# A two-layer-norm attention and expert kernel: batch 0's chain to x2 moved up a step, its division ahead of VectorE's last maximum

## The chip, the core and the metric

The kernel runs on one core of a Trainium2 chip. The metric is the device time of one execution in microseconds. A core has five engines that each work through their own queue in order: TensorE (PE, with PEld for its weight loads), VectorE (DVE), ScalarE (ACT), GpSimd (POOL) and SyncE (SP), which here only issues transfers. Engines wait for each other through semaphores.

## What is computed

One decoder layer on x of 2 batches x 256 rows x 128, in three parts, each followed by a layer norm of the sum with its input. The reference, cut to what matters:

```
x = layernorm(x + flipped rows of x where a router's score is in the upper half)
q, k, v = x Wq + bq, ctx Wk + bk, ctx Wv + bv        # 16 heads of 8, 256 queries, 512 keys
x = layernorm(x + softmax(q k' / sqrt(8)) v  Wo + bo)   # this result is called x2
shared = expert(x2, shared weights)
prob = sigmoid(x2 Wr + rb); cw = prob where it is one of the two largest of 8, else 0
x = layernorm(x2 + shared + sum over e of cw[e] * expert(x2, e))
expert(x) = (silu(x Wg) * (x Wu)) Wd                 # 128 -> 256 -> 128
```

All 8 experts and the shared one are computed for all rows, 9 per batch.

## The kernel before

Every engine's program is written out by hand as a loop over steps. Attention has 32 units (each is two heads of one batch at one half of the keys) and is a pipeline over steps n = 0 to 39:

- TensorE computes the **scores** of step n (L1029, `scores(n)`, n up to 31) into one of two `ring` buffers. VectorE takes their row **maxima** from there (L879). GpSimd splits these into two parts (L358, L359), and every fourth step TensorE brings them, transposed, into the queries (`max_rows`, L1072 and L1075, in steps 5, 9, ... 33), which ScalarE copies to `q_max` (L507).
- With them TensorE computes the **transposed scores** of unit n - 7 (`scores_t`, L1063): four matmuls on 32 of the array's rows, two for each of two `e_bank` buffers. ScalarE takes their exponentials into `probs` (L516, `exps`).
- In step n TensorE multiplies one half of the unit's `probs` by V (`p_v`, L1091), eight matmul passes on 32 of its columns, into `o_bank`. Every eight steps ScalarE copies `o_bank` to `o_sb` (`copy_o`, L525): in its steps 17, 25 and 33, and after its loop.

The three `e_bank` buffers go round in the order of use. `e_ring()` lists all uses of steps 0 to 39, and whoever takes the next buffer (`take_slot`) waits until the use three places earlier has been emptied.

When batch 0's attention is done (the first 16 units, by step 24 and `copy_o(1)`), its **chain to x2** runs under the steps of batch 1. `CHAIN_AT[0]` says in which steps TensorE does its five links: `outputs_transposed` (oT, L1111), `rows_transposed` (hT, L1119), `attn_out` (L1128), `x2_transposed` (x2T, L1139, with one filler matmul, L929, ahead of it) and `router` (L1149). oT, hT, x2T and router stand at the end of a step, behind `p_v`; `attn_out` stands right behind `scores_t`, ahead of `max_rows`. VectorE works between the links: `divide` (L753 and L760, the softmax's division, giving `h_rows`), `copy_ht` (L777, giving `ht`), `attn_out` (L768 and the statistics), `normalize` (L644, giving x2), `split_x2t` (L782 to L786) and `add_router_bias` (L797). The power of the variance is GpSimd's (L312). On VectorE these stand behind all 32 maxima.

Each expert f (0 to 17) is `up("gate", f)` and `up("up", f)` on TensorE, six matmuls of 128 x 256 each (L1167) into the `ring` buffers that the scores have left; tanh on ScalarE (L544); silu and the product on VectorE (L821, L829); and `down(f)` on TensorE (L1184). `EARLY_UP` puts gate and up of experts 0 and 1 into steps 36 to 39. From step 40 on each step does gate and up of expert f + 2 and down of expert f. Gate 0 waits for all maxima, for x2T's parts and, on the weights' side, for their split. Gate f + 2 waits for silu f, since it overwrites its bank. ScalarE's `exp_logits(0)` (L538) stands behind its 40 steps, and VectorE's ranking of the experts, `route(0)` (L803 to L815), behind the product of expert 0 and ahead of silu of expert 1.

Of the kernel before, what the change touches and what calls it, by code (L numbers as in the profile page):

```python
# [35 lines left out]
E_BANKS = 3  # L36
FIRST_EXPERT = UNITS + PV_LAG

EARLY_UP = {36: (("gate", 0),), 37: (("up", 0),), 38: (("gate", 1),), 39: (("up", 1),)}
STEPS = FIRST_EXPERT + B * FFNS  # L40

LATE = 3
# [2 lines left out]
def max_step(g):  # L45
    return 4 * g + 5
# [16 lines left out]


CHAIN = ("oT", "hT", "attn", "x2T", "router")
CHAIN_AT = ((31, 32, 33, 35, 37), tuple(FIRST_EXPERT + f for f in (1, 2, 3, 5, 6)))


def e_ring():

    slots = []
    for n in range(FIRST_EXPERT):
        if unit_of(n) is not None:
            slots += [("half", unit_of(n), 0), ("half", unit_of(n), 1)]
        slots += SIDE.get(n, ())
        slots += [("attn", 0)] if n == CHAIN_AT[0][2] else []
        slots += [("max", g) for g in range(B * SETS) if max_step(g) == n]
        slots += [(kind, 0) for kind, at in zip(CHAIN, CHAIN_AT[0]) if at == n and kind != "attn"]
    return slots
# [13 lines left out]
def decoder_layer(nc, x_rows, x_flip, row_router, ctx_t, wq_bq, wk_bk, wv, wo_wr, bv_bo_br, w_gate, w_up, w_down, out):  # L93
    ctx = ExitStack()
    with ctx:
# [184 lines left out]
        def _(pool):  # L280
# [113 lines left out]
            for f in range(B * FFNS):  # L394
                b, e = divmod(f, FFNS)
                if f == CHAIN_AT[1][2] + 1 - FIRST_EXPERT:
                    power(3, TT).then_inc(rstd_ready, 1)
# [14 lines left out]
        def _(act):  # L412
# [165 lines left out]
            for n in range(FIRST_EXPERT):  # L578
                if n in (17, 25, 33):
                    copy_o((n - 17) // 8)  # L580
                if unit_of(n) is not None:
                    exps(unit_of(n))
                for item in SIDE.get(n, ()):
                    if item[0] == "x1T":
                        copy_x1t(1)
                    elif item[0] == "q1":
                        copy_q(1)
                    else:
                        empty(item)
                if n == max(V1_AT) + 1:  # L590
                    v_of(1)
                if n == 37:
                    tanh_of(0)
                for g in range(B * SETS):
                    if n == max_step(g):
                        q_max_of(g)
# [3 lines left out]
            for f in range(B * FFNS):  # L600
                n = FIRST_EXPERT + f
# [15 lines left out]
        def _(dve):  # L617
# [132 lines left out]
            def divide(b):  # L750

                src = chain_src("oT", b)[:, :].rearrange("p (t q x) -> p t q x", t=TT, x=32)
                link(nc.vector.reciprocal(inv_den[:, :, :, :], src[:, :, :, 16:32:8].rearrange("p t q a -> p t a q")))  # L753
                if b == 1:

                    dve.wait_ge(slot_full, SLOT_OF[("hT", 0)] + 1)
                for t in range(TT):
                    own = src[:, t, :, 0:16].rearrange("p q (a k) -> p a q k", a=2)
                    inv = inv_den[:, t, :, :].unsqueeze(3).to_broadcast([P, 2, 8, DH])
                    last = nc.vector.tensor_tensor(h_rows[:, t, :].rearrange("p (a q k) -> p a q k", a=2, k=DH), own, inv, ALU.mult)  # L760
                last.then_inc(h_ready, 1)
                dve.wait_ge(h_ready, b + 1)
# [113 lines left out]
            for n in range(STEPS_ATT):  # L876
                g, t, jp = n // 4, n // 2 % 2, n % 2
                dve.wait_ge(scores_full, n + 1)
                nc.vector.tensor_reduce(neg_max[:, g, t, 2 * jp:2 * jp + 2], ring[n % 2][:, :, :], AX.X,  # L879
                                        ALU.max, negate=True).then_inc(maxima, 1)  # L880
                if n == STATS_1:
                    dve.wait_ge(residual_ready, 1)
                    statistics_of(pre_ln, TT)
                    variance_of(TT)
            divide(0)
            dve.wait_ge(ld["bv"], 16)
            copy_ht()
            attn_out(0)
# [8 lines left out]
            for f in range(B * FFNS):  # L897

                n = FIRST_EXPERT + f
# [25 lines left out]
        def _(pe):  # L925
# [227 lines left out]
            def up(part, f):  # L1153
                b, e = divmod(f, FFNS)
                if f == 0 and part == "gate":
                    pe.wait_ge(w_lo, 2 * FFNS)
                    pe.wait_ge(maxima, STEPS_ATT)
                pe.wait_ge(x2t_hi_ready, b + 1)
                hi, lo, dst, full, used = {"gate": (wg_hi, wg_lo, g_bank, g_full, silu_done),
                                           "up": (wu_hi, wu_lo, u_bank, u_full, hidden_ready)}[part]  # L1160
                if f >= 2:
                    pe.wait_ge(used, f - 1)
                for c in range(IC):
                    for k, (w, x) in enumerate(((hi, x2t_hi), (lo, x2t_hi), (hi, x2t_lo))):
                        if k == 2:
                            pe.wait_ge(x2t_split, b + 1)
                        last = nc.tensor.matmul(dst[f % 2][:, T * c:T * c + T], w[:, e, P * c:P * c + P], x[:, b, :],  # L1167
                                                start=(k == 0), stop=(k == 2))
                last.then_inc(full, 1)
# [37 lines left out]
            for n in range(STEPS):  # L1207
                if n == 0:

                    scores(0)  # L1210
                    scores(1)
                elif 1 < n < STEPS_ATT:
                    scores(n)
                if unit_of(n) is not None:
                    scores_t(unit_of(n))
                for item in SIDE.get(n, ()):
                    side(n, item)
                if n in V1_AT:
                    v_proj(1, V1_AT[n])
                if n == CHAIN_AT[0][2]:  # L1220

                    attn_out(0)
                for g in range(B * SETS):
                    if n == max_step(g):
                        max_rows(g)
                if n == FIRST_EXPERT - 1:
                    for part in EARLY_UP[n]:
                        up(*part)
                v = n - PV_LAG
                if 0 <= v < UNITS and v % 2:  # L1230
                    p_v(v // 2, 0)
                if 2 <= v <= UNITS and v % 2 == 0:
                    p_v(v // 2 - 1, 1)
                if n < FIRST_EXPERT:
                    for kind, at in zip(chain, CHAIN_AT[0]):
                        if n == at and kind is not attn_out:
                            kind(0)
                if n in EARLY_UP and n < FIRST_EXPERT - 1:
                    for part in EARLY_UP[n]:
                        up(*part)  # L1240
                if n >= FIRST_EXPERT:
                    f = n - FIRST_EXPERT
                    if f + 2 < B * FFNS:
                        up("gate", f + 2)
                        up("up", f + 2)
                    down(f)
                    for kind, at in zip(chain, CHAIN_AT[1]):
                        if n == at:
                            kind(1)
# [39 lines left out]
```

## Time and profile before

| what | value |
|---|---|
| median of 3 runs | 119.72 us (119.37 to 119.89) |
| the profiled execution | 119.45 us |
| its span, first to last instruction | 117.7 us |
| TensorE busy | 109.5 us (93%) |
| VectorE busy | 91.5 us (78%) |
| ScalarE busy | 73.4 us (62%) |
| GpSimd busy | 51.2 us (44%) |
| the chain that ended last, TensorE's share | 79% |
| attention, to the last pv | about 71.4 us |

Times in the rows further on are microseconds from the span's start. Ends of matmuls are modelled, so one matmul's row reaches past the start of the next; what a group costs is read from start to start. Units of time in rows that give a mean are ns.

### The profile page before, as it was taken

Reading aid. Unit: us, or ns where it says so; the run is one execution under the profiler, and the core shown is the slowest. Engines: PE = TensorE matmul, PEld = TensorE weight load, DVE = VectorE, ACT = ScalarE, POOL = GpSimd, SP = SyncE. Lnnn points to the kernel's source line nnn. Section 1 sums busy time; section 2 is a strip of 40 time slices with the busy share of each in tenths; the row PEclk is TensorE's granted clock in tenths of the full one; section 3 lists DMA queues with packets and bytes.
Section 4 is the critical chain, followed back from the end, with each engine's and each line's share of the span. In section 5 each row is a group of like instructions: output and inputs, shape, how many; then the busy total and the mean of one; then the engine's idle time right before and its main releaser. Section 6 shows DMA issues by size and latency. Waiting matters only on the chain.

```text
span 117.7 us, 2649 instructions
## 1 busy us (share of the span) xinstructions
PE 109.5 (93%) x960; PEld 82.9 (70%) x960; DVE 91.5 (78%) x194; ACT 73.4 (62%) x161; POOL 51.2 (44%) x105
## 2 busy tenths in 40 slices
PE   5988899999999999999999999999999999999920
PEld 5945555765565455555555778999999999999910
DVE  6499999788879898898755177776986899956672
ACT  0967587697989898998867645346564435546200
POOL 7852173549997765959111000222542206322211
PEclk9999999999999999999999999999999999999995
DMA  1847799000000000000000000000000000100001
GB/s 34 246 165 251 194 408 398 9 0 0 0 6 6 0 0 6 0 0 6 0 0 0 0 6 0 0 0 0 0 6 0 3 3 6 45 0 0 6 0 45
DMA packets 2877, 5.43 MB, mean 46 GB/s; under 512 B 432, under 2 KB 2224, under 8 KB 2480
## 3 DMA queue, kind: packets, MB, share of 16 engines
q1 hardware_dynamic: 2000, 4.40, 10.8%
q10 hardware_dynamic: 864, 0.85, 2.2%
q8 instruction: 8, 0.13, 0.4%
q14 instruction: 5, 0.04, 0.1%
HBM read 4.99 MB, written 0.26 MB: 45 GB/s over the span
## 4 chain that ended last, share of the span: by engine, by line
PE 79%; DVE 6%; issue 5%; DMA 4%; ACT 2%; POOLq 1%; POOL 1%; DVEq 0%
PE ring L1167 21%; PE o_bank L1091 15%; PE e_bank L1184 11%; PE ring L1029 9%; PE e_bank L1063 8%; DMA x_sb<-x_rows_dram 4%; PE e_bank L946 2%; PE e_bank L1072 2%; PE e_bank L951 2%; DVE junk L680 1%; PE e_bank L947 1%; PE e_bank L1075 1%; PE e_bank L1128 1%; PE e_bank L1111 1%; PE e_bank L1149 1%
## 5 line engine op out<-in xcount | busy, mean ns | idle before, releaser
L879 DVE TENSOR_REDUCE neg_max<-ring 128x2 f32<-128x1024 f32 x32 | 38.0, 1221 | 4.3 <-PE ring L1029 4.1
L516 ACT ACTIVATE probs<-e_bank 128x512 f32<-128x512 f32 x64 | 34.3, 597 | 7.6 <-PE e_bank L1063 7.1
L409 POOL TENSOR_TENSOR x<-x,scaled 128x256 f32<-128x256 f32 x14 | 10.4, 743 | 30.3 <-ACT scaled L560 17.9
L1091 PE MATMUL o_bank<-probs,v_aug 128*32 128x256 f32 x256 | 20.2, 391 | 0.0
L1063 PE MATMUL e_bank<-q_max,k_band 32*128 32x256 f32 x128 | 19.0, 326 | 0.1
L1184 PE MATMUL e_bank<-wd_sb,ctx_sb 128*128 128x128 f32 x140 | 18.3, 274 | 0.0
L1184 PEld LDWEIGHTS e_bank<-wd_sb,ctx_sb 128*128 128x128 f32 x140 | 17.0, 191 | 0.0
L821 DVE SCALAR_TENSOR_TENSOR silu<-tanh_sb,ring 128x512 f32<-128x512 f32 x18 | 12.3, 685 | 4.7 <-ACT tanh_sb L544 4.4
L1029 PE MATMUL ring<-k_band,q_band 32*128 32x512 f32 x64 | 15.5, 493 | 0.3 <-ACT k_band L451 0.2
L829 DVE TENSOR_TENSOR ctx_sb<-ring,silu 128x512 f32<-128x512 f32 x18 | 12.4, 691 | 3.6 <-PE e_bank L1184 3.2
L560 ACT ACTIVATE scaled<-e_bank,weight 128x128 f32<-128x128 f32 x24 | 7.5, 366 | 11.8 <-PE e_bank L1184 11.8
L1063 PEld LDWEIGHTS e_bank<-q_max,k_band 32*128 32x128 f32 x128 | 12.7, 183 | 2.1 <-ACT q_max L507 0.8
L1029 PEld LDWEIGHTS ring<-k_band,q_band 32*128 32x128 f32 x64 | 5.8, 181 | 11.7 <-issue 10.4
L544 ACT ACTIVATE tanh_sb<-ring 128x512 f32<-128x512 f32 x18 | 10.8, 602 | 4.6 <-PE ring L1167 4.1
L1167 PE MATMUL ring<-x2t_hi,wg_hi 128*128 128x256 f32 x36 | 11.6, 323 | 0.0
L1167 PE MATMUL ring<-x2t_hi,wu_hi 128*128 128x256 f32 x36 | 10.2, 283 | 0.0
L1167 PE MATMUL ring<-x2t_hi,wu_lo 128*128 128x256 f32 x36 | 10.1, 279 | 0.0
L1167 PE MATMUL ring<-x2t_lo,wu_hi 128*128 128x256 f32 x36 | 10.0, 279 | 0.0
L1167 PE MATMUL ring<-x2t_hi,wg_lo 128*128 128x256 f32 x36 | 10.0, 279 | 0.0
L1167 PE MATMUL ring<-x2t_lo,wg_hi 128*128 128x256 f32 x36 | 10.0, 279 | 0.0
L312 POOL TENSOR_TENSOR rstd<-var_eps,neg_half 128x2 f32<-128x2 f32 x5 | 3.6, 713 | 14.0 <-DVE var_eps L638 9.3
L1091 PEld LDWEIGHTS o_bank<-probs,v_aug 128*32 128x32 f32 x256 | 5.1, 108 | 4.1 <-ACT probs L516 0.9
(166 smaller groups left out, 198.2 us busy)
## 6 DMA issues: line engine op xcount, KB each, us to landing
wg_sb<-w_gate_dram SPq DMA_DIRECT2D x1, 1152.0 KB, 5.0
wu_sb<-w_up_dram SPq DMA_DIRECT2D x1, 1152.0 KB, 8.3
wd_sb<-w_down_dram SPq DMA_DIRECT2D x1, 1152.0 KB, 10.6
ctx_sb<-ctx_t_dram ACTq DMA_DIRECT2D x2, 256.0 KB, 5.5
flip_sb<-x_flip_dram SPq DMA_DIRECT2D x2, 128.0 KB, 5.2
x_sb<-x_rows_dram ACTq DMA_DIRECT2D x1, 128.0 KB, 4.6
x_sb<-x_rows_dram SPq DMA_DIRECT2D x1, 128.0 KB, 5.2
out_dram<-x SPq DMA_DIRECT2D x1, 128.0 KB, 1.8
```

What stands on the lines that cost most here:

```text
L409: nc.gpsimd.tensor_tensor(x2_b, x2_b, scaled[:, m % 2, :], ALU.add).then_inc(added, 1)
L516: nc.scalar.activation(probs[:, w % 3, 2 * jp + half, :, :], src[:, :].rearrange("p (c t) -> p c t", c=2), ACT.Exp, scale=SCALE).then_inc( ...
L544: nc.scalar.activation(tanh_sb[:, f % 2, :], g_bank[f % 2], ACT.Tanh, scale=0.5).then_inc(tanh_done, 1)
L560: last = nc.scalar.activation(scaled[:, m % 2, D * t:D * t + D], y[:, D * t:D * t + D], ACT.Copy, scale=weight[:, b, t, e - 1:e])
L821: nc.vector.scalar_tensor_tensor(out=silu2[:, f % 2, :], in0=tanh_sb[:, f % 2, :], scalar=1.0, in1=g_bank[f % 2], op0=ALU.add, op1=ALU.mul ...
L829: nc.vector.tensor_tensor(hidden[:, f % 2, :, :].rearrange("p c t -> p (c t)"), u_bank[f % 2], silu2[:, f % 2, :], ALU.mult).then_inc(hidd ...
L879: nc.vector.tensor_reduce(neg_max[:, g, t, 2 * jp:2 * jp + 2], ring[n % 2][:, :, :], AX.X, ALU.max, negate=True).then_inc(maxima, 1)
L1029: last = nc.tensor.matmul(dst[:, jj, :], q_band[band, b, s, P * t:P * t + P], k_band[band, b, s, :], start=True, stop=True, tile_position= ...
L1063: last = nc.tensor.matmul(dst[:, T * cc:T * cc + T], k_band[band, b, s, P * c:P * c + P], q_max[band, g % 2, :], start=True, stop=True, ti ...
L1091: last = nc.tensor.matmul(o_bank[32 * j:32 * j + 32, 0:T], v_aug[:, b, 2 * cp + cc, 4 * I_OF[s] + j, :], probs[:, w % 3, j, cc, :], start= ...
L1167: last = nc.tensor.matmul(dst[f % 2][:, T * c:T * c + T], w[:, e, P * c:P * c + P], x[:, b, :], start=(k == 0), stop=(k == 2))
L1184: last = nc.tensor.matmul(rows_of(f, t), hidden[:, f % 2, c, P * t:P * t + P], wd_sb[:, e, c, :], start=(c == 0), stop=(c == IC - 1))
```

## The change

The links of batch 0's chain go from steps 31, 32, 33, 35 and 37 to 30, 31, 32, 34 and 36. VectorE's `divide(0)` goes from behind the 32 maxima to behind maximum 30, so that one maximum, that of step 31, follows it. The early gate and up products go from steps 36 to 39 to steps 35 to 38. Up 1 stood ahead of `p_v` in step 39 by a rule of its own, which is gone; in step 38 it now stands behind `p_v`. ScalarE's `tanh_of(0)` goes from its step 37 to 36. The order of the `e_bank` uses follows.

```diff
-EARLY_UP = {36: (("gate", 0),), 37: (("up", 0),), 38: (("gate", 1),), 39: (("up", 1),)}
+EARLY_UP = {35: (("gate", 0),), 36: (("up", 0),), 37: (("gate", 1),), 38: (("up", 1),)}
-CHAIN_AT = ((31, 32, 33, 35, 37), tuple(FIRST_EXPERT + f for f in (1, 2, 3, 5, 6)))
+CHAIN_AT = ((30, 31, 32, 34, 36), tuple(FIRST_EXPERT + f for f in (1, 2, 3, 5, 6)))
@@ ScalarE
-                if n == 37:
+                if n == 36:
                     tanh_of(0)
@@ VectorE
                 nc.vector.tensor_reduce(neg_max[:, g, t, 2 * jp:2 * jp + 2], ring[n % 2][:, :, :], AX.X,
                                         ALU.max, negate=True).then_inc(maxima, 1)
+                if n == CHAIN_AT[0][0]:
+                    divide(0)
                 if n == STATS_1:
...
-            divide(0)
             dve.wait_ge(ld["bv"], 16)
             copy_ht()
@@ TensorE
-                if n == FIRST_EXPERT - 1:
-                    for part in EARLY_UP[n]:
-                        up(*part)
...
-                if n in EARLY_UP and n < FIRST_EXPERT - 1:
+                if n in EARLY_UP:
                     for part in EARLY_UP[n]:
                         up(*part)
```

The file is one line longer at L881 and so the lines behind it are one higher after the change (L1063 is L1064), to L1226.

VectorE at the end of the maxima, before. The `ring` rows are maxima, `inv_den` and `h_rows` are the division, `ht` is the copy of hT:

```order
L879 TENSOR_REDUCE neg_max<-ring 128x2 x29
L753 RECIPROCAL inv_den<-e_bank 128x32
L760 TENSOR_TENSOR h_rows<-e_bank,inv_den 128x128 x2
L777 TENSOR_SCALAR ht<-e_bank,bv_sb 128x256
L768 TENSOR_TENSOR pre_ln<-e_bank,x_bo 128x256
```

and after the change:

```order
L879 TENSOR_REDUCE neg_max<-ring 128x2 x28
L753 RECIPROCAL inv_den<-e_bank 128x32
L760 TENSOR_TENSOR h_rows<-e_bank,inv_den 128x128 x2
L879 TENSOR_REDUCE neg_max<-ring 128x2
L777 TENSOR_SCALAR ht<-e_bank,bv_sb 128x256
L768 TENSOR_TENSOR pre_ln<-e_bank,x_bo 128x256
```

One maximum now stands between `h_rows` and `ht`.

TensorE from the scores of step 31 to the end of step 33, before. L1063 is st, L1091 is pv, L1111 oT, L1119 hT, L1128 the attention output, L1072 and L1075 the transposed maxima:

```order
L1029 MATMUL ring<-k_band,q_band 128x512 x2
L1063 MATMUL e_bank<-q_max,k_band 128x256 x4
L1091 MATMUL o_bank<-probs,v_aug 32x256 x4
L1111 MATMUL e_bank<-ident,o_sb 128x128 x4
L1063 MATMUL e_bank<-q_max,k_band 128x256 x4
L1091 MATMUL o_bank<-probs,v_aug 32x256 x4
L1119 MATMUL e_bank<-ident,h_rows 128x128 x2
L1063 MATMUL e_bank<-q_max,k_band 128x256 x4
L1128 MATMUL e_bank<-wor_sb,ht 128x128 x2
L1072 MATMUL e_bank<-q_band,ident_r 128x256
L1075 MATMUL e_bank<-ident_r,max_wide 128x128 x2
L1091 MATMUL o_bank<-probs,v_aug 32x256 x4
```

and after the change (from oT, now at the end of step 30):

```order
L1112 MATMUL e_bank<-ident,o_sb 128x128 x4
L1030 MATMUL ring<-k_band,q_band 128x512 x2
L1064 MATMUL e_bank<-q_max,k_band 128x256 x4
L1092 MATMUL o_bank<-probs,v_aug 32x256 x4
L1120 MATMUL e_bank<-ident,h_rows 128x128 x2
L1064 MATMUL e_bank<-q_max,k_band 128x256 x4
L1129 MATMUL e_bank<-wor_sb,ht 128x128 x2
L1092 MATMUL o_bank<-probs,v_aug 32x256 x4
L1064 MATMUL e_bank<-q_max,k_band 128x256 x4
L1073 MATMUL e_bank<-q_band,ident_r 128x256
L1076 MATMUL e_bank<-ident_r,max_wide 128x128 x2
L1092 MATMUL o_bank<-probs,v_aug 32x256 x4
```

oT is now ahead of the scores of step 31. One st stands between hT and the attention output, as before; a pv and an st now stand between the attention output and the transposed maxima, which followed it directly.

The third place is TensorE at gate 1 and up 1 (the last of gate 1 and the first of up 1 are shown). Before:

```order
L1167 MATMUL ring<-x2t_hi,wg_lo 128x256
L1167 MATMUL ring<-x2t_lo,wg_hi 128x256
L1167 MATMUL ring<-x2t_hi,wu_hi 128x256
L1167 MATMUL ring<-x2t_hi,wu_lo 128x256
L1167 MATMUL ring<-x2t_lo,wu_hi 128x256
```

and after the change:

```order
L1168 MATMUL ring<-x2t_hi,wg_lo 128x256
L1168 MATMUL ring<-x2t_lo,wg_hi 128x256
L1064 MATMUL e_bank<-q_max,k_band 128x256 x4
L1092 MATMUL o_bank<-probs,v_aug 32x256 x4
L1168 MATMUL ring<-x2t_hi,wu_hi 128x256
L1168 MATMUL ring<-x2t_hi,wu_lo 128x256
```

The last st and the pv behind it now stand between the two products.

## Rows read from the trace of the kernel before

**Rows 1.** The page: busy shares; costliest groups, with xcount, busy us, mean ns, idle before

```profile
PE 109.5 (93%) x960; PEld 82.9 (70%) x960; DVE 91.5 (78%) x194; ACT 73.4 (62%) x161; POOL 51.2 (44%) x105
...
L821 DVE SCALAR_TENSOR_TENSOR silu<-tanh_sb,ring 128x512 f32<-128x512 f32 x18 | 12.3, 685 | 4.7 <-ACT tanh_sb L544 4.4
...
L544 ACT ACTIVATE tanh_sb<-ring 128x512 f32<-128x512 f32 x18 | 10.8, 602 | 4.6 <-PE ring L1167 4.1
```

**Rows 2.** The chain that ended last, from 50 us: start, us, what

```profile
58.61 0.49 DVE ht L777
```

**Rows 3.** Timeline of PE, steps 31 to 33: start, us, instruction, xcount, idle before

```profile
55.25 0.50 PE L1029 MATMUL ring<-k_band,q_band 32*128 32x512 f32 x2
...
56.29 0.65 PE L1111 MATMUL e_bank<-ident,o_sb 128*128 128x128 f32 x4
56.88 0.65 PE L1063 MATMUL e_bank<-q_max,k_band 32*128 32x256 f32 x4
57.46 0.64 PE L1091 MATMUL o_bank<-probs,v_aug 128*32 128x256 f32 x8
58.03 0.44 PE L1119 MATMUL e_bank<-ident,h_rows 128*128 128x128 f32 x2
58.40 0.64 PE L1063 MATMUL e_bank<-q_max,k_band 32*128 32x256 f32 x4
59.24 0.68 PE L1128 MATMUL e_bank<-wor_sb,ht 128*128 128x128 f32 x4 [0.20 <-DVE ht L777]
```

**Rows 4.** Timeline of PE from step 35 on

```profile
61.72 0.68 PE L1063 MATMUL e_bank<-q_max,k_band 32*128 32x256 f32 x4
62.39 0.64 PE L1091 MATMUL o_bank<-probs,v_aug 128*32 128x256 f32 x8
...
64.59 0.39 PE L1167 MATMUL ring<-x2t_hi,wg_hi 128*128 128x256 f32 x1
...
65.50 0.51 PE L1063 MATMUL e_bank<-q_max,k_band 32*128 32x256 f32 x4
...
67.86 0.51 PE L1063 MATMUL e_bank<-q_max,k_band 32*128 32x256 f32 x4
...
68.86 0.38 PE L1167 MATMUL ring<-x2t_hi,wg_hi 128*128 128x256 f32 x1
...
70.42 1.07 PE L1091 MATMUL o_bank<-probs,v_aug 128*32 128x256 f32 x16
71.42 0.39 PE L1167 MATMUL ring<-x2t_hi,wg_hi 128*128 128x256 f32 x1
...
73.75 0.36 PE L1167 MATMUL ring<-x2t_hi,wg_hi 128*128 128x256 f32 x1
...
76.14 0.60 PE L1111 MATMUL e_bank<-ident,o_sb 128*128 128x128 f32 x4
...
76.50 0.36 PE L1167 MATMUL ring<-x2t_hi,wg_hi 128*128 128x256 f32 x1
```

**Rows 5.** Timeline of DVE from maximum 30 on

```profile
54.54 2.48 DVE L879 TENSOR_REDUCE neg_max<-ring 128x2 f32<-128x1024 f32 x2 [0.30 <-PE ring L1029]
56.99 0.36 DVE L753 RECIPROCAL inv_den<-e_bank 128x32 f32<-128x32 f32 x1
57.38 0.49 DVE L760 TENSOR_TENSOR h_rows<-e_bank,inv_den 128x128 f32<-128x128 f32 x2
58.61 0.48 DVE L777 TENSOR_SCALAR ht<-e_bank,bv_sb 128x256 f32<-128x256 f32 x1 [0.74 <-PE e_bank L1119]
...
62.23 0.60 DVE L644 TENSOR_SCALAR x<-pre_ln,moments,rstd 128x128 f32<-128x128 f32 x2 [0.84 <-POOL rstd L312]
...
71.82 0.17 DVE L815 TENSOR_TENSOR weight<-prob,top 128x16 f32<-128x16 f32 x1
```

**Rows 6.** Timeline of ACT: the last exponentials

```profile
68.39 1.09 ACT L516 ACTIVATE probs<-e_bank 128x512 f32<-128x512 f32 x2 [0.72 <-PE e_bank L1063]
```

**Rows 7.** Window 55:60.2: us, busy us of PE, PEld, DVE, ACT, POOL; granted clock, DMA

```profile
55.00:60.20 5.20, 5.00 (x55) 3.04 (x51) 3.53 (x7) 4.19 (x9) 1.31 (x4) 1.00 0.01 3
```

## The prediction

> **What bounds the kernel now.** I read the busy shares first. TensorE is busy for 109.5 of 117.7 us [rows 1], so a change that only reorders its work pays through two things: TensorE's stalls, and what a group of matmuls costs in one neighbourhood or another. The chain of waits for the stretch around the change then shows one piece that is not TensorE's: VectorE's copy of hT into `ht`, 0.49 us [rows 2]. All of batch 0's way to x2 runs under attention steps that TensorE has to do anyway, so it is late only where TensorE meets it too soon.
>
> TensorE's timeline gives the steps [rows 3, 4]. "St" is a step's transposed scores (L1063), "pv" its product with V (L1091). The reader should take starts, not durations, as overlapped matmuls read too long: what a group costs is the next group's start less its own. An undisturbed st and pv together take 1.00 us (67.86 to 68.86) [rows 4], pv alone 0.57 (57.46 to 58.03) [rows 3], so st is 0.43. Three sts around the chain cost more: 0.58 in step 32 (56.88 to 57.46), 0.84 in step 33 (58.40 to 59.24), where the attention output (L1128) stands waiting for `ht` [rows 3], and 0.67 in step 35 (61.72 to 62.39) [rows 4], where the second half waits until ScalarE has emptied a bank. Over three times 0.43 that is 0.80 us, all that a better order could win here.
>
> VectorE's timeline shows why `ht` is late: maxima 30 and 31 run back to back from 54.54 for 2.48 us, and the reciprocal starts at 56.99, as the last maximum ends [rows 5].
>
> **The change, part by part.** Nothing is added or dropped but places in four queues.
>
> *Output transposes to step 30, division ahead of maximum 31.* oT starts where step 31 began, at 55.25 [rows 3], and ends 0.65 later (the row at 56.29 [rows 3]), at 55.91. Maximum 30 ends at about 55.78 (54.54 + 1.24) [rows 5], so the reciprocal starts at 55.95. From the reciprocal's start to the end of h_rows is 0.88 us (56.99 to 57.38 + 0.49) [rows 5]: h_rows is ready at 56.83. TensorE does step 31 in the same total as before and reaches hT at 56.88; from the end of `ht` to the matmul that waits for it is 0.15 us (58.61 + 0.48 = 59.09 [rows 5], 59.24 [rows 3]), so hT starts at 56.98. Term: **+0.1 us**.
>
> *Then the last maximum.* It now stands between h_rows and `ht` on VectorE's queue. Its scores are long there, so it runs from 56.86 for 1.24 us, to 58.10. hT itself is ready at about 57.42 (56.98 + 0.44 of its row [rows 3]), so `ht` waits for the maximum, not for TensorE. It runs from 58.12 to 58.60, and the attention output starts at 58.75. Before it was 59.24: the chain is 0.5 us earlier, not a step.
>
> *The attention output to step 32.* hT ends on TensorE at 57.35 (0.37, 58.03 to 58.40 [rows 3]). One st stands between it and the attention output, as before (then step 33's, now step 32's), but `ht` comes a maximum later behind h_rows. So this st lasts from 57.35 to 58.75, 1.40 us for 0.43 of work. That is a stall of 0.97 us, where before it was 0.41. Of the other sts, step 33's should be undisturbed, as ScalarE catches up during the stall; one of the next still waits for a bank, since the copy of o (which now follows step 32's late pv), two exponentials and q_max queue up on ScalarE. I take 0.62 for it: near the 0.67 of rows 4, a little less because the stall leaves ScalarE less backlog; its bounds are 0.43 and 0.84. Sum of the sts of steps 32 to 35: before 0.58 + 0.84 + 0.43 + 0.67 = 2.52; after 1.40 + 0.43 + 0.62 + 0.43 = 2.88. Term: **+0.36 us** (bounds +0.17 and +0.58).
>
> *Two groups come apart.* The attention output stood right ahead of the transposed maxima (L1072), gate 1 right ahead of up 1. Now a pv or st is between each pair. The same work costs more alone: four transposes take 0.59 between band-shaped matmuls (56.29 to 56.88) [rows 3] and 0.36 among full-array ones (76.14 to 76.50) [rows 4]; gate 0 alone takes 0.91 (64.59 to 65.50), gate 1 and up 1 together 1.56 (68.86 to 70.42), so 0.26 less than twice 0.91 [rows 4]. Each separation costs about 0.2 us. Term: **+0.4 us** (bounds 0, if the gap can hide behind a stall, and +0.5). The Trainium skill (TensorEngine Tiling (Array Packing), Key Properties) says that a change of tiling mode, unlike a change of tile, drains the engine. By that rule two more groups standing alone are two more drains, and no order of the rest can hide them; if a change of mode were free, the sum would be 0.4 lower. The rows at 56.29 and 76.14 side with the rule.
>
> *Products a step earlier.* Gate 0 needs x2T's two parts. The attention output is 0.5 us earlier and x2 follows it by 3.59 us (59.24 to 62.23 + 0.60 [rows 3, 5]), so x2 is ready at 62.34, while TensorE comes to its transposes only after 62.9. No wait. Gate 0 waits for maximum 31 too, long past. The early products are work that is done somewhere in any case, so their place gains nothing while TensorE has no idle time at steps 36 to 39, and there it has none.
>
> *GpSimd.* Its split of the last maxima starts when maximum 31 ends, 1.1 us later than before, at 58.1. TensorE asks for it in step 33, past 60. Cost nothing, covered by steps 32 and 33.
>
> *ScalarE.* tanh of expert 0 moves ahead of the exponentials of step 37. That step carries the router, up 0 and 1.00 us of attention, which covers 1.1 of exponentials [rows 6] and 0.6 of tanh [rows 1]. Cost nothing, covered by up 0; with the cover gone it would be 0.6.
>
> *Last exponentials.* Before, gate 1 and up 1 lay between pv of step 38 and pv of step 39; now only up 1. The last exponentials end 1.62 us after their st starts (67.86 to 68.39 + 1.09) [rows 4, 6]. St, pv and up 1 (0.43 + 0.57 + 0.85) give 1.85. So it just fits, with 0.2 us to spare; cost 0, at most +0.1 if up 1 is short.
>
> Sum: 0.1 + 0.36 + 0.4 = about **+0.86 us**. The profiled execution took 119.45 us, 1.75 outside its span; it becomes 120.3. The median of the runs shown is 119.72, 0.27 above it, and becomes 120.6. I predict 120.5. A measurement of this kernel can tell about 0.5% from no change, 0.6 us.
>
> **Rivals.**
>
> *A. The stall shows, the separations don't* (or stall and serial st come out smaller). For it: the attention output now comes right behind a stall, in which the array is empty anyway. Against: gate 1 and up 1 stand in a full stretch. +0.3 to +0.55: 119.9 to 120.2, no change that can be told. Chance 0.27.
>
> *B. `ht` doesn't wait for the maximum.* If hT is already there when VectorE reaches the end of h_rows, or VectorE starts the copy under the maximum's tail, there is no stall: st of step 32 costs 0.6, the sum of the sts falls to 2.1, and with +0.1 and +0.4 the result is about even; with the separations free too it is -0.4, 119.3. It decides at 58.0: `ht` must be done then, and maximum 31 alone lasts until 58.1. Queue order speaks against it. Chance 0.06, nearly half of it faster.
>
> *C. The router's ranking comes late.* e_neg stands behind the last exponentials on ScalarE, and those move from st at 67.86 to 69.5, some 1.65 us. The ranking on VectorE, which ended at 71.99 [rows 5], then ends at 73.6, and silu of expert 1 (0.69 [rows 1]) behind it at 74.3. Gate 3 overwrites that bank; it stood at 73.75 [rows 4] and comes now at 74.6. So 0.3 us of slack are left. If the exponentials are 0.3 later still, each further us is paid in full: 120.8 to 121.3. Chance 0.08.
>
> *D. TensorE's clock falls in the stretch with the stall.* Transposes, one st and a stall of 1 us follow each other from 56.9 to 58.8. Against it: before, the same transposes and a stall of 0.41 lay between 55.0 and 60.2, TensorE was busy for 5.00 of those 5.20 us, and the granted clock was 1.00 throughout [rows 7]. For it to happen, a stall of 0.97 in place of 0.41 would have to be what tips it. At 1.2 GHz the 3 us of matmuls that follow would take up to twice as long: 121.5 to 123.5. Chance 0.02. The Trainium skill (TensorE: Matmul & The Clock Gate, Part 4: PE-mode transpose) states that transposes do not count as busy for the clock as other matmuls do, which would make oT and hT beside the stall worse than their time; the clock of 1.00 across both of them here does not bear that out.
>
> **How the numbers follow.** My forecast (+0.6 to +1.2 with the bounds of its terms, 120.2 to 120.9) has 0.57. Slower by over 0.5%: forecast's 0.55, C, D and a little of A: 0.66. Within 0.5%: most of A, B's even part and the forecast's low edge: 0.30. Faster: 0.04. The range reaches down to A and most of B's even result and up into C: 119.6 to 121.2; D and the faster part of B are left out.
>
> **What would show it.** In the profile after: VectorE goes reciprocal, h_rows, maximum, `ht`, with `ht` ending near 58.6; the attention output starts near 58.75, with a gap of 0.7 us or more ahead of it on TensorE that `ht` ends; a copy of o on ScalarE near 60; gate 1 and up 1 each cost 0.85 to 0.9; the pv of step 40 ends 0.8 to 0.9 us after 71.42 [rows 4], and from there to the end nothing differs. I am wrong if the attention output starts under 0.3 us after its st, if x2's transposes or gate 0 wait, or if the distance from the last pv to the end changes.

## The result and the profile after

| | before | after |
|---|---|---|
| median of 6 runs | 119.56 us | 120.35 us (120.11 to 121.64) |
| ratio, 95% interval | | 1.0074, 1.0039 to 1.0109 |
| span of the profiled execution | 117.7 us | 118.7 us |
| from the scores of step 30 to gate 2 | 54.01 to 71.42: 17.41 us | 54.13 to 72.37: 18.24 us |

The change makes the kernel 0.7% slower. A second set of runs gave 1.0071 (1.0036 to 1.0106). Ratios compare fast executions alone; in the slow ones, which most of these kernels have now and then, the granted clock was lower on average. Of the 1.0 us between the two spans, 0.83 lies in the stretch of the last line, 0.12 ahead of it and 0.05 behind it. The stretch reaches from the scores of step 30, the last thing that the change leaves alone, to gate 2, the first that is again in its old place. I call it **the stretch** further on, and compare it because what lies ahead of it varies between executions: the scores of step 30 start at 53.80 to 54.45 us in the profiles of the kernels below (56.57 in one whose clock fell early), while the change's stretch came out as 18.24 us and, in its second profile, 18.26.

The page's engine row after, against [rows 1]: TensorE's busy time grew by only 0.7 us, and its number of instructions is the same.

```profile
PE 110.2 (93%) x960; PEld 83.1 (70%) x960; DVE 91.7 (77%) x194; ACT 73.4 (62%) x161; POOL 51.3 (43%) x105
```

VectorE's timeline after, against [rows 5] (start, us, instruction, count, idle before and who ended it):

```profile
54.67 1.23 DVE L879 TENSOR_REDUCE neg_max<-ring 128x2 f32<-128x1024 f32 x1 [0.31 <-PE ring L1030]
56.06 0.36 DVE L753 RECIPROCAL inv_den<-e_bank 128x32 f32<-128x32 f32 x1 [0.17 <-PE e_bank L1112]
56.46 0.49 DVE L760 TENSOR_TENSOR h_rows<-e_bank,inv_den 128x128 f32<-128x128 f32 x2
56.98 1.23 DVE L879 TENSOR_REDUCE neg_max<-ring 128x2 f32<-128x1024 f32 x1
58.12 0.48 DVE L777 TENSOR_SCALAR ht<-e_bank,bv_sb 128x256 f32<-128x256 f32 x1
```

The reciprocal is 0.93 us earlier, but `ht` only 0.49. There is no idle time ahead of `ht`: hT had been computed since about 57.5 (57.09 + 0.41, the first line of hT below), and `ht` stood in the queue behind the maximum. TensorE's timeline after, the same columns, against [rows 3, 4]:

```profile
55.37 0.66 PE L1112 MATMUL e_bank<-ident,o_sb 128*128 128x128 f32 x4
...
56.40 0.64 PE L1092 MATMUL o_bank<-probs,v_aug 128*32 128x256 f32 x8
57.09 0.41 PE L1120 MATMUL e_bank<-ident,h_rows 128*128 128x128 f32 x2
57.43 0.81 PE L1064 MATMUL e_bank<-q_max,k_band 32*128 32x256 f32 x4
58.74 0.68 PE L1129 MATMUL e_bank<-wor_sb,ht 128*128 128x128 f32 x4 [0.51 <-DVE ht L777]
59.35 0.64 PE L1092 MATMUL o_bank<-probs,v_aug 128*32 128x256 f32 x8
...
61.41 0.74 PE L1064 MATMUL e_bank<-q_max,k_band 32*128 32x256 f32 x4
62.08 0.64 PE L1092 MATMUL o_bank<-probs,v_aug 128*32 128x256 f32 x8
...
68.55 0.39 PE L1168 MATMUL ring<-x2t_hi,wg_hi 128*128 128x256 f32 x1
...
69.46 0.50 PE L1064 MATMUL e_bank<-q_max,k_band 32*128 32x256 f32 x4
69.89 0.64 PE L1092 MATMUL o_bank<-probs,v_aug 128*32 128x256 f32 x8
70.46 0.39 PE L1168 MATMUL ring<-x2t_hi,wu_hi 128*128 128x256 f32 x1
...
71.37 1.07 PE L1092 MATMUL o_bank<-probs,v_aug 128*32 128x256 f32 x16
72.37 0.38 PE L1168 MATMUL ring<-x2t_hi,wg_hi 128*128 128x256 f32 x1
```

Read by starts: st ahead of the attention output takes 1.31 us (57.43 to 58.74), the row's own idle of 0.51 being only the part that the modelled ends leave over. The attention output alone takes 0.61, gate 1 and up 1 take 0.91 each. ScalarE's copy of o starts at 60.06, near the 60 of the forecast; GpSimd splits the last maxima from 58.27 to 58.76, well before TensorE brings them at 60.36. Behind 72.37 nothing differs that matters: to the end of the span it is 46.3 us in both.

### The profile page after: what moved, and what is told of

The parts are those of the page before. It is cut to its first block, busy times and chain, and to the rows that moved or that the text cites. A ratio compares the mean times of both kernels' runs of the same rounds, so it can differ in the third digit from the quotient of the medians.

```text
span 118.7 us, 2650 instructions
## 1 busy us (share of the span) xinstructions
PE 110.2 (93%) x960; PEld 83.1 (70%) x960; DVE 91.7 (77%) x194; ACT 73.4 (62%) x161; POOL 51.3 (43%) x105
## 4 chain that ended last, share of the span: by engine, by line
PE 78%; DVE 6%; issue 6%; DMA 4%; ACT 2%; POOL 1%; POOLq 1%; SPq 0%; DVEq 0%
PE ring L1168 21%; PE o_bank L1092 15%; PE e_bank L1185 11%; PE ring L1030 8%; PE e_bank L1064 7%; DMA flip_sb<-x_flip_dram 4%; PE e_bank L1073 2%; PE e_bank L947 2%; PE e_bank L952 2%; DVE junk L680 1%; PE e_bank L948 1%; PE e_bank L1076 1%; PE e_bank L1129 1%; PE e_bank L1112 1%; PE e_bank L1150 1%
## 5 line engine op out<-in xcount | busy, mean ns | idle before, releaser
L1064 PE MATMUL e_bank<-q_max,k_band 32*128 32x256 f32 x128 | 18.9, 326 | 0.1
L560 ACT ACTIVATE scaled<-e_bank,weight 128x128 f32<-128x128 f32 x24 | 7.5, 365 | 11.8 <-PE e_bank L1185 11.8
L1064 PEld LDWEIGHTS e_bank<-q_max,k_band 32*128 32x128 f32 x128 | 12.7, 183 | 2.1 <-ACT probs L516 0.6
```

The lines of the kernel that those rows point to most:

```text
L560: last = nc.scalar.activation(scaled[:, m % 2, D * t:D * t + D], y[:, D * t:D * t + D], ACT.Copy, scale=weight[:, b, t, e - 1:e])
L1064: last = nc.tensor.matmul(dst[:, T * cc:T * cc + T], k_band[band, b, s, P * c:P * c + P], q_max[band, g % 2, :], start=True, stop=True, ti ...
```

## The experiments

For each kernel, the stretch of its profiled execution against the 17.41 us of before, in us, and the ratio of its runs to before with the interval. The change's ratio is that of its second set of runs.

| edit | stretch | ratio (95%) |
|---|---|---|
| the change | +0.83 | 1.0071 (1.0036 to 1.0106) |
| change, `ht` ahead of maximum 31 | +0.34 | 1.0043 (1.0019 to 1.0066) |
| change, gate 1 with up 1 in step 38 | +0.86 | 1.0069 (1.0052 to 1.0085) |
| change, products in steps 36 to 39 | +0.96 | 1.0098 (1.0060 to 1.0137) |
| change, attention output in 33 | +0.74 | 1.0051 (1.0025 to 1.0077) |
| change, division behind all maxima | +11.8 | 1.1020 (1.0979 to 1.1062) |
| the same, its stall filled | +1.90 | 1.0165 (1.0121 to 1.0209) |
| before, oT, hT and division early | +0.25 | 1.0029 (1.0016 to 1.0043) |
| the same, attention output behind pv 32 | +0.18 | 1.0011 (0.9989 to 1.0033) |
| before, one more product apart | +0.15 | 1.0019 (0.9988 to 1.0051) |

The stretch and the ratio (times 119.5 us) agree to within 0.25 us everywhere but in the sixth row, where they differ by 0.4. None of the ten beats the kernel before; for two of them (the last and the last but one) the interval includes 1. Each stretch is one profile, so differences below 0.1 us between kernels are not shown by the runs' ratios and rest on the rows alone.

**`ht` ahead of the last maximum.** The edit to the change, on VectorE:

```diff
                 if n == CHAIN_AT[0][0]:
                     divide(0)
+                    dve.wait_ge(ld["bv"], 16)
+                    copy_ht()
...
-            dve.wait_ge(ld["bv"], 16)
-            copy_ht()
             attn_out(0)
```

> The change, but with VectorE's copy of hT into ht also ahead of its last maximum (order: division, ht, maximum 31). My theory (the largest term is the stall ahead of the attention output, because ht stands behind maximum 31): ht starts as hT is ready, at about 57.6, the attention output starts near 58.2 instead of 58.74, the transposed scores ahead of it take 0.7 to 0.8 us instead of 1.31, and the kernel is 0.5 to 0.6 us faster than the change: 0.3 us slower than before, ratio 1.002 to 1.004. The last maximum ends near 59.3 and its parts near 59.9, just when TensorE wants them. Rival (the stall is only where lost time shows, and the loss comes from the products standing apart and from the early places): the attention output starts earlier, but TensorE waits as long at the transposed maxima or at x2's transposes, and the ratio stays at 1.007.

VectorE and TensorE of this run:

```profile
57.48 0.48 DVE L777 TENSOR_SCALAR ht<-e_bank,bv_sb 128x256 f32<-128x256 f32 x1 [0.70 <-PE e_bank L1120]
57.88 1.21 DVE L879 TENSOR_REDUCE neg_max<-ring 128x2 f32<-128x1024 f32 x1
```

```profile
57.27 0.81 PE L1064 MATMUL e_bank<-q_max,k_band 32*128 32x256 f32 x4
58.11 0.57 PE L1129 MATMUL e_bank<-wor_sb,ht 128*128 128x128 f32 x3
```

Now `ht` waits for TensorE, and the st is 0.84 us instead of 1.31. The stretch falls by 0.49, the ratio from 1.0071 to 1.0043. By the rows the maximum ahead of `ht` is worth 0.5 us of the 0.83; the ratios say 0.3 us, and their intervals overlap, so they alone don't tell the two kernels apart. The late maximum costs nobody anything: the transposed maxima follow their st by 0.44 us (59.29 to 59.73). It is slightly less than I expected (0.5 to 0.6 us, ratio 1.002 to 1.004), and 0.84 is exactly what step 33 showed in the kernel before: it is the way hT, `ht`, attention output with one st to cover it. The +0.34 that is left is 0.12 for the wait for h_rows and 0.44 for the groups standing apart, less 0.14 by which the four sts are shorter than before (2.38 for 2.52), and some hundredths elsewhere.

**Gate 1 with up 1.** The edit to the change:

```diff
-EARLY_UP = {35: (("gate", 0),), 36: (("up", 0),), 37: (("gate", 1),), 38: (("up", 1),)}
+EARLY_UP = {35: (("gate", 0),), 36: (("up", 0),), 38: (("gate", 1), ("up", 1))}
```

> The change, but with gate 1 moved from step 37 to step 38, right ahead of up 1. Theory (a full-array group that stands alone between the band-shaped ones costs 0.2 us more): gate 1 and up 1 take 1.56 to 1.6 us together instead of 0.91 + 0.91, and the last product with V ends 0.2 to 0.25 us earlier than in the change; ratio to before 1.005. Rival (standing alone costs nothing, the 0.2 us is a different spacing of the same work): the pair takes as long as before the edit in sum with what follows, and the ratio stays at 1.007.

TensorE's timeline, step 38 of this run:

```profile
68.30 0.74 PE L1064 MATMUL e_bank<-q_max,k_band 32*128 32x256 f32 x4
68.97 0.64 PE L1092 MATMUL o_bank<-probs,v_aug 128*32 128x256 f32 x8
69.54 0.39 PE L1168 MATMUL ring<-x2t_hi,wg_hi 128*128 128x256 f32 x1
```

The pair takes 1.61 us (69.54 to 71.15, its pv), 0.21 less than apart, as the theory says. But the time didn't move (1.0069 where the theory wanted 1.005 and the rival 1.007): the st of step 38, 0.43 in the change, is 0.67 now (68.30 to 68.97). Without gate 1 in front of it, it comes 1.00 us after the st of step 37 (67.30 to 68.30) where it came 1.91 us after it (67.55 to 69.46), before ScalarE, whose two exponentials of a step take 1.09 us [rows 6], has emptied a bank. A group that stands alone costs 0.2 us and, where ScalarE is behind, gives 0.24 back as cover. My term was right in its size and wrong in its sum.

**Products back in 36 to 39**, chain and division as in the change:

```diff
-EARLY_UP = {35: (("gate", 0),), 36: (("up", 0),), 37: (("gate", 1),), 38: (("up", 1),)}
+EARLY_UP = {36: (("gate", 0),), 37: (("up", 0),), 38: (("gate", 1),), 39: (("up", 1),)}
```

(with tanh in step 37 and up 1 ahead of pv in step 39).

> The chain part of the change alone: all five links and the division as in the change, but gate, up and tanh of the first experts in steps 36 to 39 as before. Theory: products a step earlier bring nothing and cost nothing in sum: one group less stands apart (-0.2 us), but the transposed scores of step 36 have no full-array group ahead of them and wait for a bank as in every second step (+0.23 us); ratio 1.006 to 1.008, as the change. Rival (my separation term): 0.2 us faster than the change, ratio 1.005; rival two (the early products were the costly part): 1.003 or less.

```profile
63.51 0.64 PE L1092 MATMUL o_bank<-probs,v_aug 128*32 128x256 f32 x8
64.45 0.39 PE L1064 MATMUL e_bank<-q_max,k_band 32*128 32x256 f32 x2 [0.30 <-DVE x2t L786]
```

The wait that takes gate 0's place is not the one I named. Step 36's st takes over the bank of x2T, and VectorE's third copy of it (L786) had not read it yet: pv to st takes 0.94 us instead of 0.57. The stretch is 0.13 longer than the change's. The ratio, 1.0098, lies above the 1.006 to 1.008 that I expected, though its interval reaches into it; the runs don't tell this kernel from the change, but both of my rivals, which wanted less (1.005 and 1.003), are out. By the rows, once the chain is early, gate 0 in step 35 is cover for the next st, and worth a little more than the separation it brings with it costs.

**The front of the chain alone.** The edit to the kernel before:

```diff
-CHAIN_AT = ((31, 32, 33, 35, 37), tuple(FIRST_EXPERT + f for f in (1, 2, 3, 5, 6)))
+CHAIN_AT = ((30, 31, 33, 35, 37), tuple(FIRST_EXPERT + f for f in (1, 2, 3, 5, 6)))
...
+                if n == CHAIN_AT[0][0]:
+                    divide(0)
...
-            divide(0)
```

> The kernel before, with only oT and hT a step earlier (30 and 31) and the division behind maximum 30; the attention output, x2's transposes, the router and the early products stay in steps 33, 35, 37 and 36 to 39. Theory: ht still ends near 58.6, but the attention output now has a product with V and another step's transposed scores in front of it, so it doesn't wait; of the 0.80 us of stalls of before, 0.2 to 0.4 go, nothing stands apart that did not before, and it is 0.1 to 0.3 us faster than before, ratio 0.997 to 0.999. Rival (it is the division ahead of the last maximum that costs, through the late maximum or the first wait for h_rows): as slow as the change or near it, ratio 1.003 or more.

This one missed, and it is the one that teaches most. TensorE, steps 32 and 33 of this run:

```profile
57.84 0.64 PE L1092 MATMUL o_bank<-probs,v_aug 128*32 128x256 f32 x8
58.41 0.50 PE L1064 MATMUL e_bank<-q_max,k_band 32*128 32x256 f32 x4
58.85 0.71 PE L1129 MATMUL e_bank<-wor_sb,ht 128*128 128x128 f32 x4
59.66 0.39 PE L1073 MATMUL e_bank<-q_band,ident_r 128*128 128x256 f32 x1
59.88 0.33 PE L1076 MATMUL e_bank<-ident_r,max_wide 128*128 128x128 f32 x2
```

and ScalarE's exponentials of step 33, first and second half:

```profile
59.01 1.09 ACT L516 ACTIVATE probs<-e_bank 128x512 f32<-128x512 f32 x2
```

`ht` is early and the attention output does not wait: its st takes 0.44. But the transposed maxima start at 59.66, 1.25 us after that st (before: 58.40 to 59.68, 1.28). By the order of the `e_bank` uses they take over the bank of the st's first half, which ScalarE has to empty first; it starts on it at 59.01, behind its copy of o, and in the kernel before at 59.00. That is a second wait, hidden in before under the wait for `ht` and ending at about the same moment. Removing the first alone gave next to nothing (0.03 us), and the rest of the edit cost more: 0.12 for the wait for h_rows, and 0.16 in step 32's st (0.74 for 0.58, as oT delayed the exponentials it waits for).

**The same, attention output behind pv.** `CHAIN_AT` (30, 31, 32, 35, 37), with TensorE's call of `attn_out(0)` in step 32 moved from behind st to behind pv.

> The kernel before with oT and hT in steps 30 and 31, the division behind maximum 30, and the attention output at the end of step 32, behind the product with V; the rest as before. Theory: ht is done as TensorE gets to the attention output (no stall over 0.1 us), and the transposed maxima of step 33 no longer wait for the bank of the same step's transposed scores, for which they stood 0.37 us in the run with the front alone; against that the attention output stands alone, 0.2 us. Ratio 0.999 to 1.001, so 0.2 to 0.3 us faster than the front alone. Rival (the front alone was slower through the late maximum): the wait at the transposed maxima stays, and the ratio is 1.003 or more.

```profile
57.74 0.81 PE L1064 MATMUL e_bank<-q_max,k_band 32*128 32x256 f32 x4
58.48 0.64 PE L1092 MATMUL o_bank<-probs,v_aug 128*32 128x256 f32 x8
59.05 0.71 PE L1129 MATMUL e_bank<-wor_sb,ht 128*128 128x128 f32 x4
59.69 0.51 PE L1064 MATMUL e_bank<-q_max,k_band 32*128 32x256 f32 x4
60.28 0.39 PE L1073 MATMUL e_bank<-q_band,ident_r 128*128 128x256 f32 x1
```

```profile
59.80 0.42 DVE L768 TENSOR_TENSOR pre_ln<-e_bank,x_bo 128x256 f32<-128x256 f32 x1 [0.89 <-PE e_bank L1129]
```

The first wait is gone: the attention output follows pv by 0.57. The second is smaller and another one: the maxima follow their st by 0.59 where 0.43 is undisturbed. They now take over the bank of the attention output, which VectorE's first instruction behind it (L768, the lower line) has read by 60.22. The kernel is level with before. By the stretch it is 0.07 us ahead of the front alone, where I wanted 0.2 to 0.3; by the ratios it would be 0.2, and their intervals overlap. The rows show why: the attention output takes 0.64 standing alone and st to maxima 0.59, together 1.23 us, against 0.44 + 0.81 = 1.25 in the front alone. Standing alone and the new wait take back nearly all that the order gives.

**Attention output back in 33**, the rest as in the change (`CHAIN_AT` (30, 31, 33, 34, 36)).

> The change with the attention output back in step 33, ahead of the transposed maxima; x2's transposes stay in step 34. Theory: the stall ahead of the attention output goes (its transposed scores take 0.43 to 0.6 us), but the transposed maxima wait 0.4 us for a bank, as in the run with the front alone, and x2 is then ready only 3.6 us after the attention output, at about 62.5, while TensorE reaches x2's transposes at about 62.1: a new wait of 0.2 to 0.5 us there. Ratio 1.006 to 1.009, as the change or a little worse. Rival (the attention output's place in step 32 is what costs, so putting it back mends it): ratio 1.004 or less.

```profile
62.37 0.49 PE L930 MATMUL e_bank<-all_one 128*128 128x128 f32 x2
63.18 0.44 PE L1140 MATMUL e_bank<-ident,x 128*128 128x128 f32 x2 [0.32 <-DVE x L644]
```

The waits move as expected: the transposed maxima stand 0.81 us behind the attention output's start (59.50 to 60.31) as in the front alone, and filler to x2's transposes is 0.81 us instead of 0.33. The ratio, 1.0051, lies below the 1.006 that I wanted at least, and its interval holds both that and the rival's 1.004, so the runs decide neither. The stretch is 0.09 shorter than the change's. One stall has been exchanged for two smaller ones.

**One more product apart**, up 0 of step 37 between st and pv in the kernel before:

```diff
+                if n == 37:
+                    up("up", 0)
                 v = n - PV_LAG
...
-                if n in EARLY_UP and n < FIRST_EXPERT - 1:
+                if n in EARLY_UP and n < FIRST_EXPERT - 1 and n != 37:
```

> The kernel before with one product more standing apart and nothing else: up 0 goes from behind the router (end of step 37) to between the transposed scores and the product with V of the same step. Theory (a full-array group alone between band-shaped ones costs 0.2 us more, whatever stands around it): router about 0.67 us instead of 0.47, up 0 about 0.9 as before; the last product with V ends 0.2 us later than in the kernel before, ratio 1.001 to 1.002. Rival (what stands between the groups pays by giving ScalarE time, so only the sum counts): no change, ratio 1.000.

Up 0 takes 0.91 (65.90 to 66.81) and the router behind pv 0.54 (67.38 to 67.92), together 1.45 where they took 1.36 (66.50 to 67.86 before). So by the rows this separation costs 0.09 us, half of what I said; most of the rest of the +0.15 is in the last pair (1.60 for 1.56). The runs can't tell it from nothing. It is the same work between other neighbours, so by the rows the price of standing alone is not one number: 0.09 here, 0.18 for the attention output and the transposed maxima in the change (0.61 + 0.48 against 0.44 + 0.47), 0.21 to 0.26 for gate and up.

**Division behind all maxima**, the rest as in the change:

```diff
-                if n == CHAIN_AT[0][0]:
-                    divide(0)
...
+            divide(0)
             dve.wait_ge(ld["bv"], 16)
             copy_ht()
```

> The change with VectorE's division put back behind all 32 maxima; everything else as in the change. Theory: the reciprocal starts when maximum 31 ends, at about 57.8 instead of 56.06, h_rows ends near 58.7, hT starts near 58.8 instead of 57.09 and stalls TensorE for 1.6 us there, then ht stalls the attention output again for 0.3 us; the attention output starts near 59.9, 1.1 to 1.2 us later than in the change, and the ratio to before is 1.015 to 1.018. Rival (the division's place doesn't matter, as ht waits for maximum 31 either way): the ratio stays near 1.007.

The stalls came as expected, the time did not: 132.05 us where 1.015 to 1.018 would be 121.5. TensorE's timeline of this run:

```profile
58.46 0.41 PE L1119 MATMUL e_bank<-ident,h_rows 128*128 128x128 f32 x2 [1.62 <-DVE h_rows L760]
58.80 0.51 PE L1063 MATMUL e_bank<-q_max,k_band 32*128 32x256 f32 x4
59.64 1.13 PE L1128 MATMUL e_bank<-wor_sb,ht 128*128 128x128 f32 x4 [0.34 <-DVE ht L777]
60.70 1.08 PE L1091 MATMUL o_bank<-probs,v_aug 128*32 128x256 f32 x8
```

and windows of it (us, busy us and count of PE, PEld, DVE, ACT, POOL, then the granted clock and the DMA):

```profile
56.00:59.70 3.70, 1.74 (x21) 0.81 (x17) 2.46 (x5) 1.45 (x3) 0.41 (x2) 1.00 0.02 4
59.70:83.60 23.90, 23.90 (x137) 14.04 (x138) 6.77 (x24) 8.74 (x20) 0.72 (x1) 0.50 0.00 1
83.60:119.00 35.40, 35.40 (x308) 35.32 (x308) 27.69 (x62) 17.85 (x45) 10.74 (x15) 1.00 0.02 5
```

From 59.7 to 83.6 us the granted clock is 0.50, the 1.2 GHz level, and the groups take up to nearly double: pv 1.02 (60.70 to 61.72) for 0.57, st 0.72 (61.72 to 62.44) for 0.43. Before it fell, TensorE had been busy for 1.74 of 3.70 us. The mean granted clock was 0.90 or lower in all six runs of this kernel, against 0.96 to 1.00 in those of the change. Where it fell is known for the profiled run alone.

**The same with its stall filled**: seven matmuls of 128 x 128 into a `ring` buffer that is free by then, ahead of hT, whose result nobody reads.

```diff
             def rows_transposed(b):
+                if b == 0:
+                    pe.wait_ge(maxima, STEPS_ATT - 1)
+                    keep_busy(ring[0][:, 0, :], 7)
```

> The change with the division behind all maxima, as in the run that took 132 us, but with seven filler matmuls of 128 x 128 (1.5 us of TensorE work on data that nobody reads) ahead of hT, in the place of its 1.7 us stall. Theory (the ten lost microseconds were the granted clock, which fell to half at 59.7 us behind the stall; the wait itself cost 1.1 us over the change): the clock stays at 1.00 through the stretch, the attention output starts near 59.8, and the ratio to before is 1.015 to 1.018. Rival (the wait itself, or what it does to the other engines' queues, costs the time): the ratio stays near 1.10.

```profile
56.82 1.83 PE L929 MATMUL ring<-all_one 128*128 128x128 f32 x14
58.51 0.41 PE L1122 MATMUL e_bank<-ident,h_rows 128*128 128x128 f32 x2
```

```profile
56.00:59.70 3.70, 3.36 (x35) 2.45 (x31) 2.46 (x5) 1.40 (x3) 0.41 (x2) 1.00 0.02 4
59.70:83.60 23.90, 23.90 (x224) 18.73 (x225) 13.69 (x37) 13.86 (x31) 2.95 (x4) 1.00 0.00 1
```

hT starts at 58.51 against 58.46, so every other engine's work lies where it lay. The clock stays at 1.00, the ratio is the 1.015 to 1.018 expected, and 9.9 of the 11.8 us are gone, so they were the clock's. What is left, 1.90 us over before, is 1.07 over the change: that is the price of the wait itself.

**The change again.**

> The change itself once more, to narrow its ratio: 1.006 to 1.009, with the stall ahead of the attention output at 0.85 to 0.95 us and the clock at 1.00 from 50 to 113 us. If its clock falls in a run behind the stall, as it did with the division last, that run is some microseconds longer.

Ratio 1.0071. The stall ahead of the attention output was 0.89 us (st 59.88 to 61.20, less 0.43) and the clock 1.00 from 50 to 113 us, both as expected. But the profiled execution took 122.86 us, as its clock had fallen at 26.8 us, ahead of anything that the change touches. Its windows, in the columns of above:

```profile
23.00:26.70 3.70, 3.66 (x22) 2.39 (x21) 2.71 (x4) 3.52 (x10) 1.52 (x5) 1.00 0.00 0
26.70:33.50 6.80, 6.80 (x49) 3.37 (x48) 3.46 (x3) 3.62 (x8) 5.10 (x12) 0.50 0.00 1
```

TensorE had been busy for 3.66 of 3.70 us before this fall, exactly as in the first profile of the change, where the clock stayed at 1.00. So the clock also falls in some executions without a stall to set it off. None of the 18 runs of the change shows the loss of ten microseconds that the stall with the division last brought in all six of its runs.

## Why the prediction was right, and where it was not

It said +0.86 us and 120.5; the stretch grew by 0.83 and the median is 120.35, 0.79 over the 119.56 of before. The three terms measured 0.12, 0.33 and 0.44 us, 0.89 in all, so the sum did not come out by errors that cancel; groups a few hundredths shorter (hT 0.34 for 0.37, the st of step 31 and its scores 0.44 for 0.47) make up the rest. The range of +0.6 to +1.2 was called that of the terms' bounds, but these add up to +0.27 at the low end.

- *Division and h_rows.* Reciprocal at 55.95 forecast, 56.06 measured; hT waits 0.12 us (pv takes 0.69), forecast 0.1. Right.
- *Stall ahead of the attention output.* Order on VectorE, the end of `ht` (58.60 in both) and the attention output's start (58.75 forecast, 58.74) came as worked out, but by two differences that cancel: the whole profile lies 0.12 us later from step 30 on, and VectorE came to `ht` 1.14 us after the last maximum's start (56.98 to 58.12), not 1.26, as `ht` starts 0.09 before that row ends. That they meet to 0.01 us is luck. So the st took 1.31 us, forecast 1.40. The four sts sum to 2.85, forecast 2.88: +0.33 for +0.36. Moving `ht` ahead of the maximum took 0.49 us out of the stretch, which shows the cause. Rival B did not occur.
- *What it replaced.* Here the argument failed, although the sum held. The sum takes step 33's 0.84 us whole, whatever it waits for. But I put the 0.41 us of it that is no work down to `ht` alone, and called all 0.80 us of stalls what a better order could win. The front of the chain alone made `ht` early and gained 0.03 us at this place, since the wait for a bank ended at about the same time; the whole kernel was 0.25 us slower in the stretch.
- *One later st waits for a bank.* 0.67 us (61.41 to 62.08), forecast 0.62.
- *The separations.* Forecast 0.4, measured 0.18 + 0.26 = 0.44 by rows; rival A, that they would not show, did not occur. But the second is no loss that could be taken back in that way: joined in step 38, the pair saved 0.21 us and let that step's st wait for 0.24. The forecast counted the price of a group and left out its value as cover, and "no order of the rest can hide them" does not hold for the time as a whole. The Trainium skill's rule (TensorEngine Tiling (Array Packing), Key Properties), that a change of mode drains the engine, agrees in direction with the rows, 0.09 to 0.26 us for a group more that stands alone. That a drain is what costs is not shown: no run separates it from another price of standing apart.
- *Products a step earlier.* Neither x2's transposes nor gate 0 waited, as forecast. That their place gains nothing is not borne out by the rows: left in steps 36 to 39, they made the stretch 0.13 us longer. The runs can't tell this from nothing.
- *Last exponentials and ranking.* They end at 71.08, pv of step 39 starts at 71.37 (slack 0.29, forecast 0.2). Silu of expert 1 ends at 74.20, gate 3 starts at 74.70: 0.5 us of slack, forecast 0.3. Rival C did not occur.
- *The clock (rival D).* It did not fall at the stall of the change: granted 1.00 with TensorE busy for 3.14 of the 3.70 us from 56.0 to 59.7. But behind the 1.62 us stall of the division last it did, and its price, 9.9 us, was several times what I had put on it, because I reckoned with 3 us at the low clock and it stayed there for 23.9. The forecast asked whether a stall of 0.97 us would tip the clock; 0.89 did not, in two profiles.

## What to carry to other kernels

A link that is moved a step earlier is only as early as the queue it passes through lets it be: here 0.93 us gained at the division became 0.49 at `ht`, as one 1.2 us maximum was let in between. A wait that ends when another ends shows only one of the two in the profile; before pricing its removal, look at what the next instruction on that engine waits for. And a group of full-array matmuls between other shapes has a price of its own and a value as cover; both have to be in the sum.

## What the runs showed of the hardware

Two stalls on TensorE, of 1.62 and 0.34 us by their rows, cost not 2 but nearly 12 us over the kernel before, as the granted clock fell to the 1.2 GHz level and stayed there for 23.9 us, though TensorE was busy all that time. Stalls of 0.9 us in the same place left it at 1.00. Seven filler matmuls in the first stall kept it up. The Trainium skill (TensorE: Matmul & The Clock Gate, What's actually happening) says that the gate goes by how busy the engine has been recently. The fall behind the stalls agrees with it. Two measurements do not: the clock stayed at the low level for 23.9 us with TensorE busy throughout, and in the change's second profile it fell at 26.8 us though TensorE had been busy for 3.66 of 3.70 us. Why it took 23.9 us to rise again I did not test. The work at the low clock is mostly attention's band-shaped matmuls (st and pv), and the clock rose 0.4 us after the first long run of full-array ones began (gate 2, at 83.18). That such a run is needed is unlikely: in the change's second profile the clock rose at 33.5 us, after 6.7 us, with only scores, st and pv on TensorE since 30.02. The reason stays open.
